# Decay and gate inputs of a gated delta-rule layer by pairs, through transposed products on a table of weights

### What is the reference?

```python
q = causal_dwconv_silu(x @ Wq.T, conv_wq)      # k and v likewise
beta = sigmoid(x @ Wb.T)
g = -exp(A_log) * softplus(x @ Wa.T + dt_bias)
q = l2norm(q) * DK ** (-0.5);  k = l2norm(k)
def step(S, inp):
    qt, kt, vt, gt, bt = inp
    S = S * exp(gt)[..., None, None]
    v_new = vt - einsum('bhk,bhkv->bhv', kt, S)
    S = S + bt[..., None, None] * (kt[..., :, None] * v_new[..., None, :])
    return S, einsum('bhk,bhkv->bhv', qt, S)
o = rmsnorm(scan(step)) * norm_w * silu(x @ Wg.T)
x = layernorm(x + o @ Wo.T)
w = ternary(ffn_weight, 0.2, 0.6) + rram_variation
x = layernorm(x + ternary(x, 0.33, 0.5) @ w.T)
```

### What does the change do?

The decay and gate inputs are worked out in two groups, pair 0 first and pairs 1 to 3 later. For each pair two products take a table of weights as the stationary operand (one 128-column window of it per pair, shifted by four columns) and the tokens as the moving one, so that the result has tokens in columns; one VectorE transpose brings it to token rows in the quarters where `par` wants it, and a few adds with the bias write it there. The repeating product and the 48 copies are gone. Sigmoid becomes exp(-b), plus one, reciprocal. The running sums are taken for each group by itself. On ScalarE the evictions, SiLUs and these functions of pair 0 are put in a new order. The feed-forward weights take three VectorE operations for the ternary part instead of five; the bf16 copies are made by ScalarE, the first ahead of the evictions of pair 1, the others in `turn(0)`.

```diff
-        rep_rhs = view(gate_buf, 0, n_tiles, 2 * H, 4)
-        ab = sb("ab", [P, n_tiles, 2 * H])
-        abt = sb("abt", [P, n_tiles, 2 * H])
+        ez = sb("ez", [P, 2, PAIRS * U])
         wf = view(hid_buf, 0, KT, HID)
         wr = view(hid_buf, KT * HID, KT, HID)
         wtmp = sb("wtmp", [P, KT, HID])
+        ab_tok = wtmp[:, :, :].rearrange("p t n -> p (t n)")
...
-            sp.dma_start(wab[:, :, :], w_ab.rearrange("k p n -> p k n")).then_inc(ld_small, 16)
             sp.dma_start(nw[:, :], norm_w).then_inc(ld_small, 16)
-            sp.dma_start(alog[:, :], a_log.to_broadcast([P, H])).then_inc(ld_small, 16)
-            sp.dma_start(dtb[:, :], dt_bias.to_broadcast([P, H])).then_inc(ld_small, 16)
...
-        def spread(kind, n):
-
-
-            moves = []
-            for q in range(4):
-                rows = slice(32 * q, 32 * q + 32)
-                src = fr[rows, 1 + n, 0:n_tiles // 2 * 8 * H].rearrange(
-                    "p (k b n h c) -> p k b n h c", k=2, b=2, n=2, c=4)
-                dst = par[rows, kind, :].rearrange("p (k g n c) -> p k g n c", k=PAIRS, g=G3, n=2)
-                for kp in range(2):
-                    moves.append((dst[:, 2 * n + kp, 0:2, :, :].rearrange("p g n c -> p (g n) c"),
-                                  src[:, kp, :, :, kind * H + q, :].rearrange("p b n c -> p (b n) c")))
-                moves.append((dst[:, 2 * n:2 * n + 2, 2, :, :], src[:, :, q // 2, :, kind * H + 4 + q % 2, :]))
-            return moves
+        def pair_units(i):
+
+            lo, hi = AB_GROUPS[i]
+            return slice(lo * U, hi * U)
+
+        def cum_bank(i):
+
+            lo, hi = AB_GROUPS[i]
+            return pc[:, 3 * U * lo:3 * U * hi].rearrange("p (n u) -> p n u", n=3)
...
+            def decay_gate(i):
+
+                lo, hi = AB_GROUPS[i]
+                for k in range(lo, hi):
+                    at = AB_AT - 4 * (k - lo)
+                    for t in range(KT):
+                        mm = pe.matmul((pg, po)[i][:, :], wab[:, t, at:at + P],
+                                       xt[:, t, k * TOK:(k + 1) * TOK], start=(k == lo and t == 0),
+                                       stop=(k == hi - 1 and t == KT - 1))
+                mm.then_inc(ab_done, 1)
+
+            def decay_sums(i):
+
+                pe.wait_ge(ld_const, 16)
+                pe.wait_ge(g_in, i + 1)
+                for n, col in enumerate((C_TRI, C_STRICT, C_ONES)):
+                    mm = pe.matmul(cum_bank(i)[:, n, :], cst[:, col:col + P], par[:, 0, pair_units(i)],
+                                   start=True, stop=True)
+                mm.then_inc(cum_done, 1)
+
             pe.wait_ge(ld_wproj, 16)
             pe.wait_ge(ld_x0, 16)
             project(0, 0)
             pe.wait_ge(ld_wrest, 16)
-            for j in range(1, CONV_TILES):
+            project(0, 1)
+            pe.wait_ge(ld_ab, 16)
+            decay_gate(0)
+            for j in range(2, CONV_TILES):
                 project(0, j)
+            decay_sums(0)
             pe.wait_ge(ld_x, 16)
-            pe.wait_ge(ld_small, 16 * N_SMALL)
-            for n in range(B * T // P):
-                for t in range(KT):
-                    mm = pe.matmul(fr[:, 0, n * 2 * H:(n + 1) * 2 * H], xt[:, t, n * P:(n + 1) * P],
-                                   wab[:, t, :], start=(t == 0), stop=(t == KT - 1))
-            mm.then_inc(ab_done, 1)
-            pe.wait_ge(ld_const, 16)
-            pe.wait_ge(rep_in, 4)
-            half = B * T // P // 2
-            for n in range(2):
-                mm = pe.matmul(fr[:, 1 + n, 0:half * 8 * H], cst[:, C_REP:C_REP + P],
-                               rep_rhs[:, n * half:(n + 1) * half, :, :].rearrange("p n h c -> p (n h c)"),
-                               start=True, stop=True)
-            mm.then_inc(rep_done, 1)
-            pe.wait_ge(g_in, 24)
-            for n, col in enumerate((C_TRI, C_STRICT, C_ONES)):
-                mm = pe.matmul(fr[:, 0, n * PAIRS * U:(n + 1) * PAIRS * U], cst[:, col:col + P],
-                               par[:, 0, :], start=True, stop=True)
-            mm.then_inc(cum_done, 1)
-            pe.wait_ge(beta_in, 24)
-            chunk_products(0, 1)
+            decay_gate(1)
             exponents(0)
-            chunk_products(0, 2)
-            pe.wait_ge(par_done, 3)
-            chunk_products(0, 0)
+            for g in range(G3):
+                chunk_products(0, g)
             for j in range(CONV_TILES):
                 project(1, j)
+            decay_sums(1)
             merge(0)
...
+            act.dma_start(alog[:, :], a_log).then_inc(ld_small, 16)
+            act.dma_start(dtb[:, :, :], dt_bias).then_inc(ld_small, 16)
+            act.dma_start(wab[:, :, :], w_ab.rearrange("k p n -> p k n")).then_inc(ld_ab, 16)
...
                 merge_out(k)
+                if first(k):
+                    weight_part(1)
                 if front and not first(k):
                     tile_out_of_psum(k + 1, 5)
                 if front:
@@ -756,6 +759,8 @@
                     solved_out(k, b)
                     if front and b == 1:
                         silu(k + 1, 2)
+                if first(k):
+                    weight_part(2)
...
+            def soft_plus(i):
+
+                act.wait_ge(ab_in, i + 1)
+                z, b = ez[:, 0, pair_units(i)], ez[:, 1, pair_units(i)]
+                act.activation(b, par[:, 1, pair_units(i)], ACT.Exp, scale=-1.0)
+                act.activation(z, z, ACT.Exp, scale=-1.0).then_inc(act_own, 1)
+                act.wait_ge(act_own, i + 1)
+                act.activation(z, z, ACT.Ln, bias=1.0).then_inc(soft_done, 1)
+
+            def decays(i):
+                act.wait_ge(cum_done, i + 1)
+                act.activation(par[:, 2:5, pair_units(i)], cum_bank(i), ACT.Exp).then_inc(par_done, 1)
+
+            def weight_part(n):
+
+                act.wait_ge(w_in, n + 1)
+                act.activation(wsplit[:, n, :, :], wf[:, :, :], ACT.Copy,
+                               scale=0.5 if n == 0 else 1.0).then_inc(w_split, 1)
+
+            act.wait_ge(ld_small, 16 * N_SMALL)
+            act.activation(alog[:, :], alog[:, :], ACT.Exp).then_inc(alog_exp, 1)
             act.wait_ge(ld_conv, 16)
             act.wait_ge(zeroed, 4)
-            for j in range(CONV_TILES):
-                tile_out_of_psum(0, j)
-            for j in range(CONV_TILES):
+            tile_out_of_psum(0, 0)
+            tile_out_of_psum(0, 1)
+            tile_out_of_psum(0, 2)
+            soft_plus(0)
+            tile_out_of_psum(0, 3)
+            silu(0, 0)
+            silu(0, 1)
+            tile_out_of_psum(0, 4)
+            silu(0, 2)
+            tile_out_of_psum(0, 5)
+            square(0)
+            decays(0)
+            exp_d(0)
+            for j in range(3, CONV_TILES):
                 silu(0, j)
-            act.wait_ge(ld_small, 16 * N_SMALL)
-            act.activation(alog[:, :], alog[:, :], ACT.Exp).then_inc(alog_exp, 1)
-            act.wait_ge(abt_abs, 1)
-            act.activation(abt[:, :, 0:H], abt[:, :, 0:H], ACT.Exp).then_inc(act_own, 1)
-            act.wait_ge(act_own, 1)
-            act.activation(abt[:, :, 0:H], abt[:, :, 0:H], ACT.Ln, bias=1.0).then_inc(soft_done, 1)
-            act.activation(abt[:, :, H:2 * H], ab[:, :, H:2 * H], ACT.Tanh, scale=0.5).then_inc(soft_done, 1)
-            act.wait_ge(rep_done, 1)
-            for dst, src in spread(1, 1):
-                act.activation(dst, src, ACT.Copy).then_inc(beta_in, 1)
-            act.wait_ge(g_in, 12)
-            for dst, src in spread(1, 0):
-                act.activation(dst, src, ACT.Copy).then_inc(beta_in, 1)
-            square(0)
-            act.wait_ge(cum_done, 1)
-            for n in range(3):
-                act.activation(par[:, 2 + n, :], fr[:, 0, n * PAIRS * U:(n + 1) * PAIRS * U],
-                               ACT.Exp).then_inc(par_done, 1)
-            exp_d(0)
+            soft_plus(1)
             upper_right(0)
+            weight_part(0)
             for j in range(CONV_TILES):
                 tile_out_of_psum(1, j)
+            decays(1)
             for k in range(PAIRS):
...
-                own(dve.scalar_tensor_tensor(out=c2[:, :], in0=rt, scalar=0.5, in1=pair_row(1, k),
-                                             op0=ALU.mult, op1=ALU.mult))
+                own(dve.tensor_tensor(c2[:, :], rt, pair_row(1, k), ALU.mult))
...
                 head_eps(k)
                 if front:
                     conv_taps(k + 1, 0)
+                if first(k):
+                    ffn_weights(2)
                 inverse(k)
...
+            def decay_gate(i):
+
+                lo, hi = AB_GROUPS[i]
+                n = hi - lo
+                dve.wait_ge(ab_done, i + 1)
+                own(dve.transpose(ab_tok, (pg, po)[i][:, :]))
+                both = par[:, 0:2, pair_units(i)].rearrange("p s (k x) -> p s k x", k=n)
```

(162 more changed lines are left out.)

### What did one profiled run look like?

One profiled execution on the slowest core, in us unless ns is written; L12 is line 12 of the kernel. 1 busy time (PEld: TensorE's weight loads), 2 busy tenths in 40 slices (PEclk: granted clock), 3 DMA queues, 4 the chain that ended last, 5 costly groups with the idle time before them and its releaser, 6 DMA issues.

```text
span 391.5 us, 15257 instructions
## 1 busy us (share of the span) xinstructions
PE 259.1 (66%) x6994; PEld 189.7 (48%) x6994; DVE 282.5 (72%) x718; ACT 140.7 (36%) x280; POOL 9.1 (2%) x14
## 2 busy tenths in 40 slices
PE   1992668385695929587995557859824367697431
PEld 0382433385463706486564244847623257566320
DVE  0584798986959987479769877879499843227996
ACT  0695415343553142372571314725600302144010
POOL 2000100001000000010000000100000000000000
PEclk9985598759999877786998959888958566998895
DMA  7700000000000010000010100000010001001001
GB/s 244 280 0 0 3 2 0 3 5 3 6 3 2 2 54 2 3 6 4 5 56 1 54 3 3 5 3 5 21 36 3 0 3 57 5 6 55 3 0 54
DMA packets 8016, 9.78 MB, mean 25 GB/s; under 512 B 1808, under 2 KB 7056, under 8 KB 7952
## 3 DMA queue, kind: packets, MB, share of 16 engines
q1 hardware_dynamic: 7024, 8.41, 6.3%
q10 hardware_dynamic: 928, 0.39, 0.4%
HBM read 6.70 MB, written 2.10 MB: 22 GB/s over the span
## 4 chain that ended last, share of the span: by engine, by line
PE 47%; DVE 31%; issue 13%; ACT 7%; DMA 2%; DVEq 0%; SPq 0%; ACTq 0%
PE fr L324 11%; PE pj L335 7%; PE pj L347 6%; PE pg L324 5%; PE pc L324 5%; PE po L324 4%; PE fr L502 4%; PE fr L586 2%; DMA xt<-x_t 2%; DVE r_all L868 2%; DVE t_all L867 2%; DVE t_all L866 2%; ACT x_buf L731 2%; DVE o_all L1035 1%; DVE m_o L1029 1%
## 5 line engine op out<-in xcount | busy, mean ns | idle before, releaser
L888 DVE SCALAR_TENSOR_TENSOR conv_buf<-raw,wconv,conv_buf 128x512 f32<-128x512 f32 x72 | 52.8, 750 | 16.1 <-ACT conv_buf L634 14.4
L335 PE MATMUL pj<-xt,wproj 128*128 128x512 f32 x96 | 47.4, 640 | 13.0 <-DMA xt<-x_t 8.0
L335 PEld LDWEIGHTS pj<-xt,wproj 128*128 128x128 f32 x96 | 18.8, 205 | 34.4 <-issue 24.8
L633 ACT ACTIVATE raw<-pj 128x512 f32<-128x512 f32 x24 | 14.3, 598 | 42.0 <-PE pj L335 42.0
L479 PE MATMUL pc<-wout,o_ch 128*128 128x256 f32 x36 | 13.8, 560 | 17.2 <-DVE o_ch L1055 17.2
L347 PE MATMUL pj<-xt,wproj 128*128 128x512 f32 x48 | 24.1, 620 | 0.5 <-issue 0.5
L1019 DVE TENSOR_TENSOR mq<-fr,ad 128x512 f32<-128x512 f32 x12 | 8.3, 692 | 18.5 <-PE fr L324 18.4
L479 PEld LDWEIGHTS pc<-wout,o_ch 128*128 128x128 f32 x36 | 10.3, 296 | 21.2 <-DVE o_ch L1055 19.0
L490 PE MATMUL pg<-identb,tok_buf 128*128 128x128 bf16 x24 | 3.1, 311 | 24.5 <-DVE tok_buf L1095 24.5
L324 PE MATMUL fr<-kga,wu 32*32 32x64 f32 x768 | 12.6, 215 | 7.9 <-issue 7.9
L660 ACT ACTIVATE kq<-conv_buf 64x256 f32<-64x256 f32 (+1 forms) x24 | 11.4, 484 | 16.2 <-DVE conv_buf L888 16.0
(11 more groups left out here) (171 smaller groups left out, 609.0 us busy)
## 6 DMA issues: line engine op xcount, KB each, us to landing
xt<-x_t SPq DMA_DIRECT2D x1, 1536.0 KB, 10.8
res<-x SPq DMA_DIRECT2D x3, 512.0 KB, 4.0
out<-hid_buf SPq DMA_DIRECT2D x6, 256.0 KB, 2.9
wproj<-w_proj SPq DMA_DIRECT2D x1, 1024.0 KB, 8.9
xt<-x_t SPq DMA_DIRECT2D x1, 512.0 KB, 6.6
kq<-x SPq DMA_DIRECT2D x1, 512.0 KB, 3.9
out<-wu SPq DMA_DIRECT2D x2, 256.0 KB, 2.1
wout<-w_out SPq DMA_DIRECT2D x1, 384.0 KB, 10.6
```

What stands on the lines that cost most here:

```text
L335: mm = pe.matmul(pj[:, j % 2, :], wproj[:, t, j * P:(j + 1) * P], xt[:, t, k * TOK:(k + 1) * TOK], start=(t == 0), stop=(t == KT - 1))
L633: act.activation(raw[:, j, :, TAPS - 1:], bank, ACT.Copy)
L888: e = dve.scalar_tensor_tensor(out=conv[:, d, :, :], in0=raw[:, d, :, m:m + T], scalar=wconv[:, j, m:m + 1], in1=conv[:, d, :, :], op0=ALU ...
```

### What were the times without the change?

| | |
|---|---|
| time, median of 2 runs | 394.64 us (394.63 to 394.64) |
| time of the profiled execution | 393.31 us, span 391.5 us |
| mean granted TensorE clock | 0.816 of full speed |
| VectorE (DVE) busy | 282.5 us, 72% of the span |
| TensorE (PE) busy | 259.1 us, 66% |
| ScalarE (ACT) busy | 140.7 us, 36% |
| chain of waits that ended last | PE 47%, DVE 31%, issue 13%, ACT 7%, DMA 2% |

### Faster or slower?

Slower: a run takes 0.52% more time than it did.

The changed kernel takes 394.83 us (median of 43 runs), the kernel before 392.51 us (42 runs taken with them): ratio 1.0052, 95% interval 1.0032 to 1.0072. It is 0.5% slower. The profiled execution of the changed kernel, 396.77 us, is one of its slow runs (1.6% above its fastest, 0.5% above its median; the ratio leaves such runs out) and that of the kernel before, 393.31 us, is not (0.2% above its median), so about 1 us of what differs between these two traces is their own.

What follows compares the result with a forecast made beforehand. The prediction took pair 0's merge to wait for pair 1's projections, paced by ScalarE's evictions behind the weight copy. A merge 1.7 us later, nothing changed behind it: 394.6 + 1.7 = 396.3 us, range 392.8 to 399.5.

Steps and rivals of the forecast that it cites:

- The serial stage ahead of the factors is taken apart: Before pair 0's first factors: the reduction of the squares starts near 35 us instead of 46.26, 11 us earlier.
- The new transpose: On VectorE, in the stage before the reduction of the squares: one added transpose takes about 1.1 us.
- The chain from the reduction to the weights: VectorE's work from the reduction's start until it delivers the feed-forward weights: 24.7 us, weights at about 60 us.
- The copy holds up the evictions: ScalarE, before pair 1's evictions: copy done at 60.6 us, evictions before began at 58.84; projections end near 70.5, before 68.69.
- The merge begins 1.7 us later: Pair 0's merge on TensorE: begins near 71.5 us instead of 69.83, behind projections ending near 70.5; inverse ready near 66.5.
- The second group's running sums: Between the end of pair 1's projections and pair 0's merge: they take about 1 us.
- The forecast's strongest other way: Early table load and fewer stalls: VectorE's chain 3.5 us forward, projections no longer delay the merge, 392.5 us; no own chance.
- Behind the merge nothing changes: Everything after pair 0's merge, to the end of the kernel: unchanged, 0 us added to the sum.

### Why was the prediction right in its number and half right in its reasons?

The forecast was 396.3 us against 394.6 before, 0.4% slower; measured is 0.5% slower (394.83 against 392.51 us, ratio 1.0052, interval 1.0032 to 1.0072). The number held, but by luck: it was summed from a delay that did not come, and a loss came that the sum did not have.

**Main cause.** The kernel is slower because its gain ahead of pair 0's merge (the products on TensorE that complete the triangular inverse) is lost before the merge begins, and a shift of TensorE's instruction stream then costs 1.0 to 1.4% in the turns (all that comes behind pair 0's inverse).

First, the gain. The reduction of the squares, which opens pair 0's factors, starts 14.3 us earlier (31.99 against 46.26 us), 12.9 us without the 1.4 us by which the first load landed earlier. Of these, 6.3 us go to VectorE, which now does work for pairs 1 to 3, work on the feed-forward weights and the values' transposes between the reduction and the inverse (29.7 us from one to the other, 23.5 before). The other 6.4 us go to a wait: ScalarE makes a copy of the feed-forward weights before it moves pair 1's projections out of PSUM (the evictions), waits 8.28 us for VectorE to deliver them, and the projections end when the inverse has been ready for 6.4 us. With the copy alone put behind the evictions the merge began at 61.25 instead of 68.15 us, and the kernel took 0.987 of the kernel before (0.9799 to 0.9942) instead of 1.005.

Second, the shift. TensorE stops for up to 2.8 us at fixed counts of its instruction stream, 128 matmul records of the trace apart, wherever the next block of instructions has not landed yet. The change removes 46 matmul records ahead of the merge, so these breaks fall elsewhere in the turns, in part just ahead of long projections that then run at a lower granted clock (four products in 3.78 us at 0.65, against 1.98 us at 1.00). With 23 dummy products (46 records, their result read by nobody) put into TensorE's idle time the changed kernel took 0.995 of the kernel before (0.9913 to 0.9987); with 64 of them (128 records, a whole period, which leaves the breaks where the change put them) it stayed slower, 1.0074 (1.003 to 1.0118); the kernel before with nothing but the shift took 1.0136 (1.0076 to 1.0196).

- **The serial stage ahead of the factors is taken apart: right, undersized.** The reduction was put near 35 us and came at 31.99. The evictions of pair 0 start at 10.43 us instead of 13.14: 1.4 us of that is the first load, and the rest is a table load of 1.28 us that an exponential now takes before the first projection is done. The new transpose took 0.71 us, not 1.1.
- **The chain from the reduction to the weights: right.** Forecast was 24.7 us; VectorE delivers the weights at 56.28 us, 24.3 us behind the reduction's start.
- **The copy holds up the evictions: right, shown by moving it.** Its price against the same kernel without that order is 1.8 to 2.0%, some 7 us.
- **The merge begins 1.7 us later: wrong.** It began 1.7 us earlier (68.15 against 69.83 us), since the reduction came 3.0 us before its forecast; with the earlier load taken off, 0.3 us earlier. The second group's running sums ahead of it took 0.79 us (about 1 was forecast). That the projections, no longer the inverse, release the merge was right. The forecast's strongest other way, VectorE's chain 3.5 us forward and the merge no longer held up by the projections, came true in its first half (3.0 us) alone.
- **"Behind the merge nothing changes": wrong, and this is the step that failed.** The turns of the profiled kernel after need 316.8 us from pair 0's full inverse to the end, those before 310.3; some 1 us of that belongs to the two executions. In one session the changed kernel's turns took 311.6 us with the shift (128 records added) and 304.1 without it (46 put back). The page of the kernel before showed 13% of the chain as "issue", and the prediction didn't ask what sets where that falls.
- **The inverse comes earlier, but not by the change.** It is ready 73.2 us after the first projection in the kernel before, 71.6 in the changed kernel, 71.9 in the kernel before with the shift alone, and 73.3 in the changed kernel with the 46 records put back. At equal positions of the breaks the front of the changed kernel gains 0.3 us at most.

So two errors of opposite sign met: a merge that was forecast 1.7 us later and wasn't, and turns that were forecast unchanged and lost some 4 to 5 us (the ratios of the shift, 1.0 to 1.4%). At an unchanged position of the breaks the change is worth the 0.5% gain that the dummies uncovered. Which of its parts gives those 2 us isn't settled; by the times above it isn't the front.

### What carries over to other kernels?

An operation that moves from a busy engine to an idle one takes its wait along: ahead of a queue of work that others need, an idle engine becomes a blocked one, so look at when the operand is ready and what stands behind. When a change alters the number of instructions ahead of a long stretch of very short ones, the whole stretch can move by a per cent (here 1.0 to 1.4%) for that alone, so measure the change again with a few dummies in idle time before calling its idea good or bad. A chain with 13% of "issue" is a reason to widen a forecast in both directions.

### What did the runs show of the hardware?

TensorE's stream stops at fixed counts. The waits of the profiled kernel after, TensorE, those put down to "issue":

```profile
PE fr L316 <- issue: 17.9, 11, 2.4
PE pg L316 <- issue: 16.1, 11, 2.5
...
PE pc L316 <- issue: 5.3, 3, 1.9
...
PE po L316 <- issue: 2.1, 2, 1.6
```

The columns are us in total, times, and the longest. These are 27 waits of up to 2.5 us, 41.4 us in all (36.1 us in the kernel before). All but one (0.71 us) are breaks about 128 matmul records apart, or a multiple of that, in stretches where the matmuls are 32x32 and short; in this trace none stands at a long product. 54 packets (0.88 MB) on the instruction queue stand against 13,896 records of TensorE, dummies in front move the breaks by their number, and in this trace each of the 26 breaks ends 1.2 to 1.5 us behind the landing of a packet: TensorE waits there for its next block of instructions.

The Trainium skill, page "Runtime: NRT & Kernel Launch", section "Instruction fetch mechanics", says that instructions are refilled in blocks of 16 KiB, 256 instructions; the trace agrees, with 257 records to a packet. The same section calls the cost of crossing such a boundary "mostly hidden". Here the measurement differs, and it decides: the breaks can make up 41 of the 55 us of "issue" in the chain (14% of the span), and where they fall is worth 1.0 to 1.4% of the time.

A break goes with more loss than its own length. In the changed kernel with 128 dummy records in idle time, one ended 0.3 us ahead of a projection; the granted clock around that was 0.65, and four products took 3.78 us. With 46 dummy records the break ended 0.8 us ahead, and the same four took 1.98 us at 1.00.
